# Attention times values: each 49-column weight tile loaded as tiles of 32 and 17 columns

### Which function is being tuned?

```python
xs = jnp.roll(x, shift=(-SHIFT, -SHIFT), axis=(1, 2))
xw = xs.reshape(N, nH, WIN, nW, WIN, C).transpose(0, 1, 3, 2, 4, 5)
xw = xw.reshape(N * num_win, L, C)                      # L = 49 tokens of a window
qkv = xw @ qkv_w.T + qkv_b
qkv = qkv.reshape(N * num_win, L, 3, HEADS, d).transpose(2, 0, 3, 1, 4)
q, k, v = (qkv[0], qkv[1], qkv[2])
q = q * d ** (-0.5)                                     # d = 8
attn = jnp.einsum('bhqd,bhkd->bhqk', q, k) + bias[None]
...
attn = jax.nn.softmax(attn, axis=-1)
out = jnp.einsum('bhqk,bhkd->bhqd', attn, v)
out = out.transpose(0, 2, 1, 3).reshape(N * num_win, L, C)
out = out @ proj_w.T + proj_b
```

### What was edited?

Each product of `times_v` is issued as two: one for queries 0 to 31 and one for queries 32 to 48. The first goes to partitions 64w to 64w + 31 of `pO` and the second to 64w + 32 to 64w + 48. The moving operand is the same in both, and so is the signal at the end of the step.

```diff
                 for h in range(HP):
                     col = VC * (HP * p + h)
                     for w in range(2):
-                        mm = pe.matmul(pO[64 * w:64 * w + L, col:col + VC], P32[j % 3][:, 2 * h + w, :],
-                                       V[U % 2][:, 2 * p + w, h, :, :], start=True, stop=True)
+                        for q0, q1 in ((0, 32), (32, L)):
+                            mm = pe.matmul(pO[64 * w + q0:64 * w + q1, col:col + VC], P32[j % 3][:, 2 * h + w, q0:q1],
+                                           V[U % 2][:, 2 * p + w, h, :, :], start=True, stop=True)
                 mm.then_inc(pv_made, 1)
```

### What does the profiler show before the change?

The page is one execution under the profiler, slowest core; times in us unless marked ns, Lnnn a source line. Parts: engine busy times, 40 slices in busy tenths (PEclk is TensorE's granted clock), DMA queues, the critical chain, the costliest instruction groups (busy, mean ns, idle before and its releaser), DMA issues.

```text
span 3112.0 us, 147651 instructions
## 1 busy us (share of the span) xinstructions
PE 2996.6 (96%) x60544; PEld 2464.3 (79%) x60544; DVE 2851.8 (92%) x4883; ACT 2245.5 (72%) x4705; POOL 2653.0 (85%) x2974
## 2 busy tenths in 40 slices
PE   4999999999999999999999999999999999999995
PEld 2888888888888888888888888888888888888883
DVE  4999999999999999999999999999999999999993
ACT  2577777777777777777777777777777777777765
POOL 4688889888889888889888889888889888888886
PEclk8999999999999999999999999999999999999995
DMA  3333333333343333333333333333333333333320
GB/s 82 90 92 90 94 98 89 93 95 91 93 98 90 91 96 90 94 97 91 91 97 91 93 97 91 90 94 95 92 93 96 90 92 98 91 91 91 78 74 25
DMA packets 385703, 280.24 MB, mean 90 GB/s; under 512 B 261931, under 2 KB 384908, under 8 KB 385036
## 3 DMA queue, kind: packets, MB, share of 16 engines
q1 hardware_dynamic: 384652, 270.69, 35.2%
q10 hardware_dynamic: 384, 0.11, 0.0%
HBM read 39.35 MB, written 38.54 MB: 25 GB/s over the span
## 4 chain that ended last, share of the span: by engine, by line
PE 89%; ACT 5%; issue 2%; SPq 1%; POOL 1%; DVE 1%; ACTq 0%; DMA 0%; DVEq 0%; POOLq 0%
PE pP L480 22%; PE pO L495 19%; PE pS L468 9%; PE pM L450 6%; PE pM L518 5%; PE pM L573 5%; PE pM L402 3%; PE pM L408 3%; PE pM L508 3%; PE pM L409 3%; PE pM L410 3%; PE pM L596 2%; PE pM L566 1%; PE pM L567 1%; PE pM L585 1%
## 5 line engine op out<-in xcount | busy, mean ns | idle before, releaser
L1080 POOL TENSOR_TENSOR T<-T,MX 128x588 f32<-128x588 f32 x1024 | 1205.6, 1185 | 407.5 <-DVE MX L842 407.1
L677 ACT ACTIVATE P<-pP 128x588 f32<-128x588 f32 x1024 | 672.2, 656 | 527.3 <-PE pP L480 521.0
L480 PE MATMUL pP<-K,T 113*128 113x113 f32 x6144 | 819.6, 270 | 1.2 <-ACT P L677 1.1
L842 DVE TENSOR_REDUCE MX<-T 128x12 f32<-128x588 f32 x1024 | 778.3, 760 | 26.0
L835 DVE TENSOR_TENSOR T<-pS,table 128x588 f32<-128x588 f32 x1024 | 780.5, 762 | 19.2 <-PE pS L468 17.4
L495 PEld LDWEIGHTS pO<-V,P 128*49 128x49 f32 x24576 | 646.8, 125 | 158.7 <-ACT P L677 68.9
L495 PE MATMUL pO<-V,P 128*49 128x18 f32 x24576 | 747.6, 200 | 0.4 <-DVE O L872 0.4
L480 PEld LDWEIGHTS pP<-K,T 113*128 113x128 f32 x6144 | 603.3, 141 | 94.0 <-POOL T L1080 1.4
L468 PE MATMUL pS<-KE,QS 128*64 128x196 bf16 (+1 forms) x8192 | 466.9, 231 | 17.3 <-DMA KE<-KS 16.3
L468 PEld LDWEIGHTS pS<-KE,QS 128*64 128x64 bf16 x8192 | 310.1, 110 | 18.9 <-DMA KE<-KS 17.0
L667 ACT ACTIVATE V<-pM 49x384 f32<-49x384 f32 x512 | 264.4, 516 | 43.4 <-PE pM L450 37.0
(11 more groups left out here) (105 smaller groups left out, 6251.4 us busy)
## 6 DMA issues: line engine op xcount, KB each, us to landing
KE<-KS SPq DMA_DIRECT2D x512, 147.0 KB
KS<-knh SPq DMA_DIRECT2D x768, 49.0 KB
QS<-qnh SPq DMA_DIRECT2D x768, 49.0 KB
out<-tok_out SPq DMA_DIRECT2D x384, 84.0 KB
tok_in<-x SPq DMA_DIRECT2D x224, 84.0 KB
KS<-knl SPq DMA_DIRECT2D x384, 49.0 KB
QS<-qnl SPq DMA_DIRECT2D x384, 49.0 KB
tok_in<-x SPq DMA_DIRECT2D x224, 63.0 KB
```

The costliest lines, as they stand in the source:

```text
L480: mm = pe.transpose(pP[:, c, QN * at:QN * at + QN], T[j % 4][0:QN, 2 * h:2 * h + 2, :], pick)
L677: act.activation(P32[j % 3][:, :, :].rearrange("p (c a w) q -> p c a (w q)", c=2, w=2), src, ACT.Exp).then_inc(p_made, 1)
L842: dve.tensor_reduce(MX[j % 4][:, :], T[j % 4][:, :, 0:L], AX.X, ALU.max).then_inc(maxed, 1)
L1080: pool.tensor_tensor(t, t, MX[j % 4][:, :].unsqueeze(2).broadcast_to([128, HEADS, L]), ALU.subtract).then_inc(shifted, 1)
```

### What were the times without the change?

| | before |
|---|---|
| median of 3 runs | 3112.4 us (3112.21 to 3113.8) |
| the profiled execution: time, span | 3113.8 us, 3112.0 us |
| PE (TensorE matmul) busy | 2996.6 us, 96%, 60544 matmuls |
| PEld (weight load) busy | 2464.3 us, 79%, 60544 loads |
| DVE (VectorE) busy | 2851.8 us, 92% |
| ACT (ScalarE) busy | 2245.5 us, 72% |
| POOL (GpSimd) busy | 2653.0 us, 85% |
| mean granted TensorE clock | 0.986 |
| chain that ended last, by engine | PE 89%, ACT 5%, issue 2% |
| the same by line, largest | L480 22%, L495 (the changed line) 19%, L468 9% |
| DMA queue that carries instructions (q8) | 7.95 MB |

### Faster or slower?

Run time went up by 0.67%.

The kernel with the change took 3129.4 us (median of four executions, 3127.9 to 3132.7) against 3112.4 us (3112.2 to 3113.8). All eleven executions on record lie between 3126.6 and 3143.1 us, with a median of 3132.7, and the ratio on record is 1.0067, 95% interval 1.0048 to 1.0086 (the two medians alone give 1.0054). It is slower, but by 17 us and not by the 163 us that were forecast, and it lies inside the range that the prediction gave. At a yardstick of 2% it counts as the same time, which the prediction gave a chance of 0.08. The profiled execution took 3126.6 us, with a span of 3124.8 us.

The account below looks back on a forecast made before the run. The prediction took TensorE to bound the kernel; the split products would add 0.15 to 0.17 us a step, times 1,024, 155 to 175 us, with nothing paying it back. It forecast 3,275 us, range 3,080 to 3,450.

Parts of the forecast that it names:

- the 163 us that were forecast: Whole kernel: 0.15 to 0.17 us more a step over 1,024 steps, predicted time 3,275 us; slower had chance 0.70.
- TensorE bounds the stretch, and what it gains or loses passes to the end: Steady windows: TensorE busy 394.1 to 395.1 of 400 us, so each step's change reaches the end; gains until VectorE binds.
- The two products follow each other, each with its fixed part: Products with V: 48 records, twice the fixed part; a head pair goes from 110 to 137 ns, six take 0.82 us.
- The fixed part of 14 ns in each pass: Products with V: of 55 ns a product, 41 ns are columns and 14 ns fixed in each pass, one hidden.
- The values stage as a floor of 16.9 ns a record: Values stage: 48 short bf16 records in 0.81 us, 16.9 ns each, taken as this trace's fastest bulk issue.
- Nothing else moves: Rest of the step: nothing is removed that pays the cost back; arithmetic, buffers and waits stay as they are.
- The other side: Products with V: four narrower tiles side by side, records at 10 to 12 ns, about 2,990 us; faster had chance 0.22.
- strongest counter-case: Products with V: four tiles load and multiply side by side instead of two, block about 0.54 us, time about 2,990 us.

### Why was the prediction wrong in size, and right in sign by luck?

**What the change does, by the runs.** The kernel became 17 us slower (3112.4 to 3129.4 us) because TensorE, with 166 instead of 118 instructions a step, waits for its own instruction fetches: 115 pauses, 50 us in all, in the profiled execution, none before. They outweigh what the narrower tiles gain, some 30 us net. The trace names nothing that held TensorE at these pauses; that they are waits for the fetches is read from their place, from their time, and from two more kernels. The pauses stand at one place in every 256 instructions of TensorE's stream, and end 1.2 to 1.6 us after a 16,384-byte packet of the instruction queue has landed. Where TensorE came to that place less than 2.2 us after the fetch had started, 62 of 66 times it paused; later than 3.0 us, never in 383, and in the kernel before it never came sooner than that. With the 17-column product shrunk to a single column, which leaves the instruction stream as long, there were 155 pauses (76 us) and the kernel took 3157.6 us (four executions); with the second product left out altogether there was one pause, and it took 3076.2 us (one execution). The Trainium skill, Runtime: NRT & Kernel Launch, section Instruction fetch mechanics, says that an engine's instruction memory is refilled in 16 KiB blocks of 256 instructions; by that, the traces agree (11.09 MB in 677 packets, and the distance of 256). The same section of the Trainium skill calls the cost of a block boundary mostly hidden. In the kernel before it was; with the change it was not, and the measurement decides.

**TensorE bounds the stretch, and what it gains or loses passes to the end: right in the first, only partly in the second.** It was busy 394 to 395 us of 400 before and 389 after. But with one product of 33 queries, 16 queries left out, the products gained 150 us ahead of the scores and the kernel's span only 82.

**The two products follow each other, each with its fixed part: wrong, and this is the step that failed.** The forecast made a head pair go from 110 to 137 ns, and the block from 0.66 to 0.82 us on the chain. Measured, the block holds the chain for 0.52 us, and its product starts went from 0.532 us over 24 records to 0.410 us over 48. It mis-sized the records by treating weights loaded in different column tiles as hardly overlapping. Four tiles of at most 32 columns work side by side, and the widest sets the time: 32 columns alone take 0.376 us, 17 more beside them 0.034, and a single one beside them 0.030. The width itself was read well enough: 49, 33 and 32 columns take 0.532, 0.385 and 0.376 us. From the first two I estimate 0.80 ns a column, where the forecast had 0.83. The fixed part of 14 ns in each pass was about twice too large, since it was taken from 27.5 ns a record on the chain, while records start 0.532/23 = 23.1 ns apart; by that spacing it is an estimated 7 ns. Even with 7 ns, adding the two products one behind the other would give some 0.66 us for the block, so the missed overlap is the larger error. The Trainium skill, TensorEngine Tiling (Array Packing), section Key Properties, has tiles loading and multiplying in parallel; the traces agree.

**The values stage as a floor of 16.9 ns a record: wrong.** 48 product records now start within 0.410 us, 8.7 ns apart. What a block takes in bulk in one shape was no floor for another shape.

**Nothing else moves: wrong three times.** First, tile width: the scores use 64-column tiles, and the last product is now followed by a pause of 0.110 us instead of 0.039. With one product of 33 queries in place of the two (16 left out) the pause was 0.026 us, with 32 it was 0.114, at the same 24 records. About 70 us of the 125 us that the products gained (0.122 us times 1,020) went there. The Trainium skill, TensorEngine Tiling (Array Packing), section Key Properties, says that a change of tiling mode drains TensorE; the traces agree, with these numbers. Second, in one step of four the values stage follows the scores, and it starts 0.114 us after ScalarE has made OT, however early TensorE is ready. With the products split in those steps alone, 13.7 us gained ahead of the scores came back as 13.7 us ahead of the values. Third, the instruction fetches.

**The other side was named, but not its brake.** The prediction's strongest counter-case was four tiles side by side, a block of 0.54 us and a time near 2,990 us. The mechanism is what happened, and the chain's 0.52 us for the block is near it. The time did not follow, since 0.07 us of each step went to the longer pause ahead of the scores, a quarter of the remainder to the wait for OT, and more than what was left to the pauses. The slower outcome was thus forecast for a reason that the trace refutes: the sign came out right by luck, through instruction fetches that the forecast did not have.

**My first correction also missed.** Pauses were thought to belong to the crowded slots with the values products. Splitting everywhere but there still had 86 of them and took 3117.2 us, no faster than before. Their number goes with how long the whole stream takes for 256 instructions: 6.12 us in the kernel before (no pause), 5.61 with a split in one step of four (13), 4.79 in three of four (86), 4.44 with the change (115). The pace is not all: with the single-column product beside the 32 it was about 4.5 us, and there were 155, where a fetch took 1.20 us and not 1.07.

**The sum.** Products to scores -52 us, scores to transposes +6, wait for OT +14, pauses about +45 to +50: between +13 and +18, where the spans differ by 12.8 us and the medians by 17 (20 with all eleven executions). Without the pauses the change would be worth some 30 us of gain; that is an estimate from these terms, and no kernel that keeps the change without them was tried.

### What carries over to other kernels?

Count what a split does to TensorE's instruction stream, not only to its array: here blocks of 256 instructions every 6.1 us were free and every 4.4 us cost 50 us, and the profile shows this only as "issue" gaps at a fixed remainder of 256, which end a fixed time after a packet of the instruction queue. Narrow column tiles did run side by side here, so judge a block by its widest tile, and then look at the tile width of the next block and at the next semaphore, for both can take the gain back. Compare medians of the distance between blocks with their sums: the median showed a gain of 52 us here, the sum half of it.

### What did the runs show of the hardware that was not expected?

- A 32-column tile ahead of 64-column tiles costs more than its smaller width saves: with products of 33 queries the kernel took 3031.9 us, with 32 it took 3076.2 us.
- A paused instruction starts 2.3 to 3.0 us after its fetch of 256 instructions began (median 2.6), although the packet itself takes 1.07 us in the median (1.17 to 1.20 us in the traces of the experiments); some 1.4 us pass between its end and the first instruction.
- Kernels with many such pauses scatter more: 3147.9 to 3167.0 us over 4 runs with 155 pauses, 3126.6 to 3143.1 over 11 with 115 (the change), and 3110.0 to 3127.1 over 10 with 86, where the kernel before took 3111.4 to 3120.0 over 19 on the same chip as the latter.
- Records of products of 18 columns into four tiles start 8.7 ns apart, against 23.1 ns with 49-column weights into two. The Trainium skill, TensorEngine Tiling (Array Packing), section Instruction Overhead, gives about 60 cycles of overhead for each matmul, from which I estimate 25 ns at 2.4 GHz. In this trace, with four tiles at work, the distance is a third of that, and the measurement decides.
